# Smaller sorted blocks with two feature chunks per bank, scatters without an order of their own, and a separate wait for the prompt keys

**Profiler page.** How to read it: one execution, slowest core, us unless ns; L and a number is a source line. 1 busy time by engine, 2 the same in 40 slices (tenths; PEclk the granted TensorE clock), 3 DMA queues, 4 the chain that set the end, 5 groups by cost and what they waited for, 6 DMA issues and landing times. The chain is left out here.

```text
span 3566.1 us, 52443 instructions
## 1 busy us (share of the span) xinstructions
PE 2839.8 (80%) x17500; PEld 2441.5 (68%) x17500; DVE 2441.0 (68%) x5257; ACT 1808.7 (51%) x3713; POOL 1198.5 (34%) x1120
## 2 busy tenths in 40 slices
PE   7739995799999944999389999999636783999946
PEld 4529995577777743999367777778615672888833
DVE  4427775688887863777556666667684452999978
ACT  1105552577777722555156566666333231888933
POOL 0045554422222215555432122112104444444410
PEclk9859997899999976999699999999757896999968
DMA  4034553000000004554200000000004324333110
GB/s 130 0 109 163 168 166 111 18 16 13 16 16 13 16 1 146 171 166 136 88 13 13 14 14 13 14 14 14 24 25 146 76 54 86 83 60 72 37 37 23
DMA packets 161830, 222.30 MB, mean 62 GB/s; under 512 B 22608, under 2 KB 125256, under 8 KB 161632
## 3 DMA queue, kind: packets, MB, share of 16 engines
q1 hardware_dynamic: 134944, 180.33, 17.4%
q0 software_dynamic: 12288, 25.31, 2.9%
q10 hardware_dynamic: 14400, 14.16, 1.2%
HBM read 153.75 MB, written 48.71 MB: 57 GB/s over the span
## 5 line engine op out<-in xcount | busy, mean ns | idle before, releaser
L2306 ACT ACTIVATE banks<-banks,bias 128x384 f32<-128x384 f32 (+1 forms) x352 | 202.2, 574 | 460.5 <-PE banks L2239 460.0
L2383 DVE CAST a_hi<-banks 128x384 fp32r<-128x384 f32 (+1 forms) x352 | 203.7, 579 | 274.6 <-ACT banks L2306 270.6
L946 POOL TENSOR_SCALAR probs<-probs,inv 128x1088 f32<-128x1088 f32 x128 | 150.2, 1173 | 571.5 <-DVE inv L1237 571.5
L554 POOL TENSOR_SCALAR probs<-probs,inv 128x512 f32<-128x512 f32 x256 | 177.2, 692 | 423.9 <-DVE inv L749 423.9
L2251 PE MATMUL banks<-w_hi,a_hi 128*128 128x256 f32 x1120 | 315.4, 282 | 0.0
L2251 PE MATMUL banks<-w_hi,a_lo 128*128 128x256 f32 x1120 | 315.4, 282 | 0.0
L2251 PE MATMUL banks<-w_lo,a_hi 128*128 128x256 f32 x1120 | 315.3, 281 | 0.0
L2239 PE MATMUL banks<-x_hi,w_hi 128*128 128x384 f32 (+1 forms) x704 | 256.8, 365 | 6.6 <-DVE x_lo L2353 5.5
L2239 PE MATMUL banks<-x_lo,w_hi 128*128 128x384 f32 (+1 forms) x704 | 248.6, 353 | 0.0
L2239 PE MATMUL banks<-x_hi,w_lo 128*128 128x384 f32 (+1 forms) x704 | 248.4, 353 | 0.0
L744 DVE TENSOR_REDUCE neg_max<-banks 128x1 f32<-128x512 f32 x256 | 175.5, 685 | 104.4 <-PE banks L617 104.3
(11 more groups left out here) (406 smaller groups left out, 8991.9 us busy)
## 6 DMA issues: line engine op xcount, KB each, us to landing
xT<-in_L_ffn_W SPq DMA_DIRECT2D x26, 1024.0 KB, 7.9
raw<-in_L_ffn_fc_w SPq DMA_DIRECT2D x18, 1024.0 KB, 6.7
xT<-in_L_ffn_fc_w SPq DMA_DIRECT2D x18, 1024.0 KB, 8.1
raw<-in_L_ffn_W SPq DMA_DIRECT2D x18, 1024.0 KB, 6.8
rows<-sorted_x SPq DMA_DIRECT2D x36, 384.0 KB, 3.3
sorted_y<-y ACTq DMA_DIRECT2D x36, 384.0 KB, 2.5
k_hi<-k_hi SPq DMA_DIRECT2D x32, 272.0 KB, 3.6
k_hi<-k_hi SPq DMA_DIRECT2D x64, 128.0 KB, 2.3
```

Source lines behind the costliest of these rows:

```text
L554: pool.tensor_scalar(probs[:, u % PROBS, :], probs[:, u % PROBS, :], inv[:, u % 8:u % 8 + 1], 1.0, ALU.mult, ALU.mult).then_inc(normed, 1)
L2306: act.activation(up_of, up_of, act_fn, bias=bias[:, u, f:f + 1]).then_inc(act_done, 1)
L2383: dve.tensor_copy(a_hi[f % RING][:], up_of).then_inc(hi_done, 1)
```

**Starting point.**

- time, median of 3 runs: 3562.36 us (3562.09 to 3567.62)
- span of the profiled execution: 3566.1 us
- TensorE busy (matmul): 2839.8 us, 80%
- VectorE, ScalarE, GpSimd busy: 2441.0, 1808.7, 1198.5 us
- granted TensorE clock, mean: 0.881
- first top-2 layer, its blocks: 264 to 579 us
- second top-2 layer, its blocks: 144 steps, ending ahead of 1,700 us
- attention with a prompt: 1,800 to 2,530 us, clock 0.92
- blocks of the experts that choose: 2,690 to 2,950 us, clock 0.86

**Task.**

```python
x = x + L0_xattn(layernorm(x), ctx)
x = x + L0_ffn(layernorm(x))      # top-2 of 8 experts
x = x + L1_xattn(layernorm(x), ctx)
x = x + L1_ffn(layernorm(x))      # top-2 of 8 experts
x = x + L2_xattn(layernorm(x), ctx, prompt)
x = x + L2_ffn(layernorm(x))      # each expert chooses its tokens
x = x + L3_xattn(layernorm(x), ctx)
x = x + L3_ffn(layernorm(x))

# L0_ffn (L1_ffn is the same with relu and a residual inside)
for e in range(8):
    hdn = layernorm(xf, ln_w[e], ln_b[e])
    y = gelu(hdn @ fc1_w[e] + fc1_b[e]) @ fc2_w[e] + fc2_b[e]     # 256 -> 1024 -> 256
    out = out + y * comb[:, e:e + 1]
# L2_xattn: 8 heads of 64
ctx = concatenate([context, prompt @ w_prompt, x @ w_img])
out = softmax(q @ k.T * SCALE) @ v
# L2_ffn: k = 2 * 2048 / 8 = 512
G, idx = top_k(scores.T, k)
out = zeros.at[idx].add(G * expert(xt[idx]))
```

**Patch.** The top-2 layers use blocks of 256 rows: 23 blocks, 5,888 rows. Two feature chunks share one 512-column bank, so a block has four steps instead of eight, with four up banks instead of three. The input's scale and bias are applied by ScalarE in the transposed rows' own bank, and VectorE's scaled copy is gone. The loop may have an odd number of blocks. In the layer in which experts choose, the four scatters of a block no longer wait for each other; only the last is followed by a wait for all. In the attention, the 64 prompt key columns are copied apart from the other 1,024, with a semaphore of their own, and the first scores of a packet wait for the rest.

```diff
+        k_prompt_doubled = [sem(f"k_prompt_doubled{n}") for n in range(QK_SETS)]
             for n in range(PACKETS):
-                sp.wait_ge(qk_hi, 4 * n + 4)
-                for dst, r in halves(k_hi, n):
-                    sp.dma_start(dst[P - r.stop:P - r.start, :].bitcast(F32), dst[r, :].bitcast(F32))\
-                      .then_inc(k_doubled[n % QK_SETS], 16)
+                for count, cols, doubled in ((2, slice(MAIN, KEYS), k_prompt_doubled), (4, slice(0, MAIN), k_doubled)):
+                    sp.wait_ge(qk_hi, 4 * n + count)
+                    for dst, r in halves(k_hi, n, cols):
+                        sp.dma_start(dst[P - r.stop:P - r.start, :].bitcast(F32), dst[r, :].bitcast(F32))\
+                          .then_inc(doubled[n % QK_SETS], 16)
             def prompt_rows(n):
-                pe.wait_ge(ring_free, taken(("k1", n)))
-                pe.wait_ge(k_doubled[n % QK_SETS], 32 * (n // QK_SETS + 1))
+                pe.wait_ge(ring_free, taken(("k2", n)))
+                pe.wait_ge(k_prompt_doubled[n % QK_SETS], 32 * (n // QK_SETS + 1))
             def scores(u):
+                if u % P_UNITS == 0:
+                    pe.wait_ge(ring_free, taken(("k1", packet)))
+                    pe.wait_ge(k_doubled[packet % QK_SETS], 32 * (packet // QK_SETS + 1))
...
-    UPS, RING, LAG = 3, 4, 2
+    EACH = BANK // B
+    TURNS = DC // EACH
+    UP_BANKS = [0, 1, 2] if tiles > 2 else [0, 1, 2, 5]
+    UPS, RING, LAG = len(UP_BANKS), 4, 2
+    LAST = (blocks - 1) % 2
...
-        STEPS = FCH
+        STEPS = FCH // EACH
+        W1_AT, W2_AT, X_AT = ((0, 1), (2, 3), (2, 5)) if EACH == 1 else ((0, 1), (2, 3), (1,))
+        TURN_AT = [g - 1 for g in X_AT]
+        STORE_AT, BIAS_AT = (6, 6) if EACH == 1 else (3, 2)
...
                 wait_apart(pool, y_kept, tiles * (n + 2) + t + 1, passed)
-                if t:
-                    wait_apart(pool, y_out, 16 * tiles * n + 16 * t, passed)
                 pool.indirect_dma_start(out=x_acc, out_offset=bass.IndirectOffsetOnAxis(ap=scatter_at[:, u, t:t + 1], axis=0),
                                         in_=y[:, u, t, :], in_offset=None, compute_op=ALU.add).then_inc(y_out, 16)
                 if t == tiles - 1:
...
+                for e in range(EACH):
+                    f = EACH * g + e
+                    for m, (w, x, c) in enumerate(terms):
+                        mm = pe.matmul(k.ps[:, UP_BANKS[g % UPS], e * B:(e + 1) * B], w[u][:, c, f * P:(f + 1) * P],
+                                       x[:, u, c, :], start=m == 0, stop=m == len(terms) - 1)
...
+            def scale_x(n, u, j):
+                act.wait_ge(x_turned, TURNS * (n + 2) + j + 1)
+                for m in range(EACH):
+                    c, src = EACH * j + m, k.ps[:, X_BANK, m * B:(m + 1) * B]
+                    op = act.activation(src, src, ACT.Identity, scale=cols[:, u, LN_W + c:LN_W + c + 1],
+                                        bias=cols[:, u, LN_B + c:LN_B + c + 1])
+                op.then_inc(x_moved, 1)
...
-                if affine:
-                    dve.tensor_scalar(moved[:, c, :], src, cols[:, u, LN_W + c:LN_W + c + 1],
-                                      cols[:, u, LN_B + c:LN_B + c + 1], ALU.mult, ALU.add).then_inc(x_moved, 1)
-                    dve.wait_ge(x_moved, DC * n + c + 1)
-                    src = moved[:, c, :]
...
         def routed_ffn(wg, alpha, w1, b1, w2, b2, ln_w, ln_b, act_fn, eps_again, add_norm):
-            tiles = 3
+            tiles = 2
             blocks = sorted_blocks(tiles * P)
```

More of the change, by code:

```diff
@@ L1044, in scores @@
             def scores(u):
-                h, q = u // BT % (2 * QK_SETS), u % BT
+                h, q, packet = u // BT % (2 * QK_SETS), u % BT, u // P_UNITS
+                if u % P_UNITS == 0:
+                    pe.wait_ge(ring_free, taken(("k1", packet)))
+                    pe.wait_ge(k_doubled[packet % QK_SETS], 32 * (packet // QK_SETS + 1))
                 if u >= 2:
@@ L2083, in expert_blocks @@
         cols = sb("cols", [P, 2, CHUNKS])
-        moved = sb("rows_scaled", [P, DC, B]) if affine else None
         w1_hi = [sb(f"w1_hi{u}", [P, DC, FF], F32R) for u in range(2)]
@@ L2091, in expert_blocks @@
         bias = sb("bias", [P, 2, FCH])
-        a_hi = [sb(f"a_hi{u}", [P, B], F32R) for u in range(RING)]
-        a_lo = [sb(f"a_lo{u}", [P, B], F32R) for u in range(RING)]
+        a_hi = [sb(f"a_hi{u}", [P, BANK], F32R) for u in range(RING)]
+        a_lo = [sb(f"a_lo{u}", [P, BANK], F32R) for u in range(RING)]
         y = sb("y", [P, 2, tiles, D])
@@ L2112, in expert_blocks @@
         block = ctx.enter_context(nc.Block())
-        UP_BANK, X_BANK, DOWN_BANK = 0, 3, 4
-        STEPS = FCH
+        X_BANK, DOWN_BANK = 3, 4
+        STEPS = FCH // EACH
+        W1_AT, W2_AT, X_AT = ((0, 1), (2, 3), (2, 5)) if EACH == 1 else ((0, 1), (2, 3), (1,))
+        TURN_AT = [g - 1 for g in X_AT]
+        STORE_AT, BIAS_AT = (6, 6) if EACH == 1 else (3, 2)
         def each_block(eng, body):
             body(0, 0, False, True)
-            with eng.Fori(0, blocks // 2 - 1) as i:
+            with eng.Fori(0, (blocks + 1) // 2 - 1 - blocks % 2) as i:
                 body(2 * i + 1, 1, True, True)
                 body(2 * i + 2, 0, True, True)
-            body(blocks - 1, 1, True, False)
+            if blocks % 2:
+                body(blocks - 2, 1, True, True)
+            body(blocks - 1, LAST, True, False)
         def loads(n, u, each):
@@ L2138, in load @@
                 if chosen is None:
-                    wait_apart(sp, x_turned, DC * (n + 1), passed)
+                    wait_apart(sp, x_turned, TURNS * (n + 1), passed)
                     sp.dma_start(rows[:, u, :, :], rows_in[bass.ds(n * B, B), :].rearrange("(t p) d -> p t d", p=P))\
@@ L2155, in _ @@
             else:
-                for u in range(2):
-                    sp.wait_ge(y_stored[u], loads(blocks - 2 + u, u, 1) + 16)
+                for n in (blocks - 2, blocks - 1):
+                    sp.wait_ge(y_stored[n % 2], loads(n, n % 2, 1) + 16)
         @block.gpsimd
@@ L2219, in _, with turn_rows @@
                 for t in range(tiles):
-                    scatter(blocks - 1, 1, t)
+                    scatter(blocks - 1, LAST, t)
         @block.tensor
         def _(pe):
-            pe.sem_inc(x_turned, 2 * DC)
+            pe.sem_inc(x_turned, 2 * TURNS)
             pe.sem_inc(down_done, RING)
-            def turn_rows(n, u, c):
-                if c == 0:
+            def turn_rows(n, u, j):
+                if j == 0:
                     pe.wait_ge(rows_loaded[u], loads(n, u, ROW_LOADS))
-                pe.wait_ge(x_split, DC * n + c + 1)
-                for t in range(tiles):
-                    mm = pe.transpose(k.ps[:, X_BANK, t * P:(t + 1) * P], rows[:, u, t, c * P:(c + 1) * P], k.ident[:])
+                pe.wait_ge(x_split, TURNS * n + j + 1)
+                for m in range(EACH):
+                    c = EACH * j + m
+                    for t in range(tiles):
+                        mm = pe.transpose(k.ps[:, X_BANK, m * B + t * P:m * B + (t + 1) * P],
+                                          rows[:, u, t, c * P:(c + 1) * P], k.ident[:])
@@ L2233, in turn_rows, with up @@
                 mm.then_inc(x_turned, 1)
-            def up(n, u, f):
-                pe.wait_ge(split_done, STEPS * n + f + 1 + RING - (UPS if f >= UPS else UPS - 1))
+            def up(n, u, g):
+                before = max(i for i in range(g - STEPS, g) if i % STEPS % UPS == g % UPS)
+                pe.wait_ge(split_done, STEPS * n + before + 1 + RING)
                 terms = [(w, x, c) for c in range(DC) for w, x in ((w1_hi, x_hi), (w1_hi, x_lo), (w1_lo, x_hi))]
-                for m, (w, x, c) in enumerate(terms):
-                    mm = pe.matmul(k.ps[:, UP_BANK + f % UPS, :B], w[u][:, c, f * P:(f + 1) * P], x[:, u, c, :],
-                                   start=m == 0, stop=m == len(terms) - 1)
+                for e in range(EACH):
[3 more added lines that the diff above has]
+                                       x[:, u, c, :], start=m == 0, stop=m == len(terms) - 1)
@@ L2241, in up, with down @@
                 mm.then_inc(up_done, 1)
-            def down(n, u, f):
-                if f == 0:
+            def down(n, u, g):
+                if g == 0:
                     pe.wait_ge(y_kept, tiles * (n + 1))
                     pe.wait_ge(w2_split, DC * n + 3 * DC)
[L2247 to L2254, removed]
+                pe.wait_ge(split_done, STEPS * n + g + 1 + RING)
+                for e in range(EACH):
+                    f = EACH * g + e
+                    for t in range(tiles):
+                        for m, (x, w) in enumerate(((a_hi, w2_hi), (a_hi, w2_lo), (a_lo, w2_hi))):
+                            mm = pe.matmul(k.ps[:, DOWN_BANK + 2 * u + t // 2, t % 2 * D:(t % 2 + 1) * D],
```

(111 more changed lines are left out.)

**Estimate beforehand.** The prediction took TensorE to bound the top-2 blocks. Its terms, 80 for top-2 layers, 75 for attention and 50 for scatters, sum to 205 us off 3562, giving 3357 us, range 3315 to 3410.

**Outcome.** The edit saved 7.1% of the run time.

The changed kernel takes 3310.14 us (median of 4 runs, 3306.71 to 3315.71), beside 3564.6 us before: 254.5 us less, ratio 0.9287 (95% interval 0.9271 to 0.9303). The forecast was 3357 us with a range down to 3315. The direction was right; the gain was larger than the range allowed. The change touches four of the eight sublayers: the two top-2 layers, the attention with a prompt, and the layer in which experts choose.

The account below looks back on a forecast made before the run.

Parts of the forecast that it names:

- Attention, forecast 75 us: Attention with a prompt: copying the prompt keys apart and earlier removes the wait and much slow clock, 50 plus 25 us.
- The idle term: Attention with a prompt: the prompt scores' wait for the copied keys, 50.2 us in 14 packets, goes; counted as 50.
- the second term: Attention with a prompt: much of the slower clock following each wait, at stage clock 0.92, goes too; 25 us.
- Top-2 layers, forecast 80 us: Two top-2 layers: 23 small blocks take 271 instead of 315 us, 88 for both layers, less 8 for stalls.
- the forecast 11.8 us: Top-2 layers: a 256-row block's 96 matmuls at 0.117 us take 11.2 us, with transposes about 11.8.
- the 8 us taken off for stalls: Top-2 layers: GpSimd's four splits, 9.8 us, must fit into 11.8 beside 2 MB of weights; 8 us deducted.
- The sum of 88 us: Top-2 layers: 271 instead of 315 us saves 44 us a layer, 88 for two, before stalls.
- off the path: Top-2 layers: the x scaling moved to ScalarE does not lie on the path; no gain counted.
- Scatters, forecast 50 us: Where experts choose: three waits of about 3 us per block go, 64.2 in all, counted as 50 for queued transfers.
- The way to a slower kernel: Top-2 layers: weights' loading and splitting keep blocks at 17.5 us, adding 175 against 125 gained: 3612 us; slower 0.03.

**Why the forecast of 3357 us was too high.**

The kernel went from 3564.6 to 3310.1 us. The largest single cause is one wait. In the attention with a prompt, TensorE stood still 15 times, 3.7 us on average, until all 1,088 key columns of a packet of two heads had been copied to the other half of the partitions, though the prompt scores need only 64 of them, which were ready 13 us before the others in the packet that was looked at. With that one copy and wait put back, the changed kernel takes 3417.7 us: 107.5 of 254.5 us. The smaller blocks are worth 90.0 us (3400.1 us with 384-row blocks put back), the scatters that no longer wait for each other 47.5 (3357.6 us with the wait put back), and the input's scaling in its bank about 10 (3554.1 against 3564.4 us when it alone is changed).

**Attention, forecast 75 us, measured 107.5.** Right: the page named VectorE as the releaser, the forecast took the DMA of the copied keys, and it was that. The idle term was 50 us, from a row with 14 waits; there are 15, with 54.9 us in all. The step that failed is the second term, the slower clock that follows each wait, forecast at 25 us. TensorE's busy time for the same 3,894 matmuls fell from 637.5 to 584.7 us, so it was 53. (Two other kernels with the old wait have 631.7 and 632.9 us in their profiles, so by those it is 47 or 48.) It could have been read beforehand. The stage was 704 us long at a mean clock of 0.92; with the two levels of 2.4 and 1.2 GHz, 1 and 0.5, that is 16% of the stage at half clock, about 113 us, of which half is lost: an estimate of 56 us. The forecast said that "much of" the slower clock would go, but its 25 us is less than half of that. The idling is what brings the slow clock: with 14 otherwise useless matmuls put ahead of each wait in the kernel before, the clock of the stage rose from 0.92 to 0.99 and the kernel took 3524.8 instead of 3565.5 us, although the place of the wait was as long as before (59 us against 55). The other matmuls took 45 us less, so most of the 53 us is shown this way, and 8 us stay open.

**Top-2 layers, forecast 80 us, measured 100 (90 and 10).** Right: in the steady blocks TensorE alone sets the pace, and a block of 256 rows takes the forecast 11.8 us (1,690 matmuls in 200 us at 100 a block). Two steps failed. The first is the 8 us taken off for stalls behind GpSimd, which splits the 2 MB of weights of a block into rounded part and rest: there are none in the steady stretch, TensorE is busy 200.0 of 200 us while GpSimd is busy 161.8. The sum of 88 us without that deduction agrees with the 90.0 measured. The second is that the scaling of the input, moved from VectorE to ScalarE, was put "off the path" and so at nothing, and it is worth up to 10 us. In the steady blocks it is off the path. At a layer's start the chain from transposed rows to the first matmul is exposed: in the first layer, from the first scaling to the first up matmul it takes 6.6 us in the kernel before, 4.5 with the scaling alone changed, and 2.4 with the whole change, where both halves of the input go through in one bank. The two layers got 7.7 us shorter with the scaling alone changed; the chain accounts for some 2 us of the first layer's 4.7, and the rest is not shown.

**Scatters, forecast 50 us, measured 47.5.** Right in mechanism and size. Before, a block's period of 34.7 us (mean of four) was a ring: gathered rows, transposes, finished rows of the block before, four scatters one after another, the next gather. Three waits of about 3 us came out of it, and the period is 28.3 us. The wait for the scatters at a block's end is not longer than it was (2.6 to 3.2 us, before 2.6 to 6.1). No clock is in this gain: TensorE's busy time behind the attention fell by 2.9 us only, its idle time by 46. The Trainium skill, in DMA: Bandwidth & Descriptors, section "Two DMAs through the same engine are not ordered", says that only the completion semaphore orders one DMA behind another. That is a cost to pay for dependent transfers only, and the rows that one expert has chosen are all distinct. The trace prices it here at 3 us each.

**The way to a slower kernel, forecast with 3%,** was that weights and splits set a block's time and a small block takes the old 17.5 us. It did not occur: a block takes 11.83 us, and GpSimd is busy for 9.6 of them.

The four parts are nearly independent: measured one by one, they add up to 255.4 of 254.5 us. So the misses of the terms (+32 for the attention, +10 for the deducted stalls, +10 for the scaling, -2 for the scatters) added up, to 50: from the forecast sum of 205 to about 255. The range ended 5 us above the measured time. It allowed for unforeseen stalls, but hardly for a gain that was underrated.

**What to carry to other kernels.**

A wait that TensorE meets again and again costs its length and then the slow clock behind it, and here the second part was nearly as large as the first: price it from the stage's mean clock before guessing. Ask of every wait which bytes the next instruction really needs, and copy those apart and first. When padded blocks are TensorE-bound and weight work still fits beside the smaller block, fewer rows pay in full. Merging two steps of the other engines into one paid nothing here: with one feature chunk per bank instead of two the changed kernel took 3309.6 against 3310.1 us.

**What the runs showed of the hardware that was not expected.**

An idle stretch of only 2.24 us was followed by the 1.2 GHz level, which came 0.7 us after TensorE had started again, and lasted nearly 7 us. The same came after each of the 15 waits of 2.2 to 4.7 us. Where 14 matmuls filled the wait, 12 gaps of at most 1.5 us were left, and the clock of the stage was 0.99. Adding 210 matmuls of 512 columns in front of the waits made the kernel 40.7 us faster. Four accumulating scatters in flight together did not lengthen the wait for the last of them: it took 2.6 to 3.2 us at five block ends of the changed kernel, and 5.5, 6.1, 5.5, 3.0 and 2.6 us at five of the kernel before, where they went one by one.
